# A graph layer over a dense adjacency: block 0 multiplies raw rows, read transposed, by centred weights

## What was changed

Block 0 without normalised rows.

Subtracting each row's mean and multiplying by `w12` is the same as multiplying the raw row by `w12` with its column means taken out. So the weights are centred once (a matmul with ones, a VectorE step), and `z_and_u` multiplies raw rows. These come already transposed, in a second layout `xt` of the input, 256 KB a group, through three buffers. The root of each row (`rsall`, kept for all rows) is applied by ScalarE in `z_hi` and by VectorE in `z_lo`, tile by tile, and to `u` in the residual. `u` is copied by ScalarE, without bias; the bias is added in `aggregate_copy`. The first loads come in another order.

```diff
+XT = 3
...
+        xts = hid[:, KH - XT:, :]
...
-        gbb = sb("gbb", [P, D], F32, one)
+        gbc = sb("gbc", [P, 1], F32, one)
+        rsall = sb("rsall", [P, N // P], F32, one)
...
+            def load_xt(g):
+                sp.dma_start(xts[:, g % XT, :], xt[g * P:(g + 1) * P, :]).then_inc(xt_in[g % XT], 16)
+
+            sp.dma_start(w12s[:], w12).then_inc(w12_in, 16)
+            sp.dma_start(cst[:], consts).then_inc(cst_in, 16)
             load_x(0, 0)
-            sp.dma_start(cst[:], consts).then_inc(cst_in, 16)
-            sp.dma_start(w12s[:], w12).then_inc(w12_in, 16)
-            for g in range(1, XS):
-                load_x(g, g)
             for c in range(NC):
                 load_chunk(0, c)
+                if 1 <= c + 1 < XS:
+                    load_x(c + 1, c + 1)
+                if c == 0:
+                    sp.dma_start(gbc[:], gnn_b).then_inc(gb_in, 16)
                 if c == RAW - 1:
 
                     sp.dma_start(w1raw, w1).then_inc(w1_in, 16)
...
                     sp.dma_start(gbias[:], bg).then_inc(w_in, 16)
                     sp.dma_start(wgs[:].rearrange("p k e -> p (k e)"), wg).then_inc(w_in, 16)
                     sp.dma_start(tok[:], tokens).then_inc(w_in, 16)
+                if XT <= c + 1 < NC:
+                    sp.wait_ge(zu_done, c + 1 - XT + 1)
+                    load_xt(c + 1)
                 g = c + XS
                 if g < NC:
-                    sp.wait_ge(xn_done, g - XS + 1)
+                    sp.wait_ge(bn_done, g - XS + 1)
                     load_x(g % XS, g)
 
             def block_loads(b, s, beside=None):
...
         @block.scalar
         def _(act):
-            def split_hi(b, c):
+            def split_hi(b, c, hs=range(HC)):
 
                 act.wait_ge(raw_in[c % RAW], (b * (NC // RAW) + c // RAW + 1) * 16)
-                for h in range(HC):
+                for h in hs:
                     j = c * HC + h
                     if not (isinstance(b, int) and b == 0 and j < HL):
                         act.wait_ge(part_done, b * NH + (j - HL + 1))
                     act.copy(hi[:, j % HL, :], raw[:, c % RAW, h, :]).then_inc(hi_done, 1)
 
-            def start_apply(g):
-                act.wait_ge(nm_done, g + 1)
-                if g >= 2:
-                    act.wait_ge(xnt_done, g - 1)
-                for t in range(BT):
-                    last = act.activation(xn[:, g % 2, t, :], xg[:, g % XS, t * D:(t + 1) * D], ACT.Identity,
-                                          bias=nm[:, g % 2, t:t + 1], scale=rs[:, g % 2, t:t + 1])
-                last.then_inc(xn_done, 1)
-
-            def turned_copy(g):
-                act.wait_ge(xnt_done, g + 1)
-                if g >= 1:
-                    act.wait_ge(zu_done, g)
-                act.copy(turned[:], ps[:, TB, :]).then_inc(turned_done, 1)
-
             def z_hi(g):
                 act.wait_ge(zu_done, g + 1)
-                act.copy(zh[:, g * BN:(g + 1) * BN].rearrange("p (t d) -> p t d", t=BT),
-                         ps[:, ZB[g % 2]:ZB[g % 2] + 2, :].rearrange("p a (b d) -> p (a b) d", b=4)[:, 1::2, :]
-                         ).then_inc(zh_done, 1)
-
-
-            start_apply(0)
-            act.dma_start(gbb[:], gnn_b.partition_broadcast(P)).then_inc(gb_in, 16)
-            turned_copy(0)
-            start_apply(1)
-            split_hi(0, 0)
+                act.wait_ge(rs_done, g + 1)
+                for t in range(BT):
+                    z = (t % 2) * 2 * D + D
+                    last = act.activation(zh[:, g * BN + t * D:g * BN + (t + 1) * D], ps[:, ZB[g % 2] + t // 2, z:z + D],
+                                          ACT.Identity, scale=rsall[:, g * BT + t:g * BT + t + 1])
+                last.then_inc(zh_done, 1)
+
+            def u_copy(g):
+
+                act.wait_ge(zl_done, g + 1)
+                act.copy(u[:, g * BN:(g + 1) * BN].rearrange("p (t d) -> p t d", t=BT),
+                         ps[:, ZB[g % 2]:ZB[g % 2] + 2, :].rearrange("p a (b d) -> p (a b) d", b=4)[:, 0::2, :]
+                         ).then_inc(u_done, 1)
+
+
+            for g in range(XT):
+                act.dma_start(xts[:, g, :], xt[g * P:(g + 1) * P, :]).then_inc(xt_in[g], 16)
+            split_hi(0, 0, [0])
             z_hi(0)
-            turned_copy(1)
-            start_apply(2)
-            start_apply(3)
-            for c in range(NC):
-                if c + 1 < NC:
-                    z_hi(c + 1)
-                if c + 2 < NC:
-                    turned_copy(c + 2)
-                if c + 1 < NC:
-                    split_hi(0, c + 1)
-                if c + 4 < NC:
-                    start_apply(c + 4)
+            split_hi(0, 0, [1])
+            u_copy(0)
+            for c in range(1, NC):
+                z_hi(c)
+                split_hi(0, c)
+                u_copy(c)
             act.wait_ge(w1_in, 16)
             act.copy(w1h[:], w1raw).then_inc(w1h_done, 1)
             act.wait_ge(w_in, 16 * 4)
+            act.wait_ge(gb_in, 16)
 
             def aggregate_copy(q, s):
 
                 act.wait_ge(part_done, q * NH + NH)
-                act.copy(turned[:], ps[:, AGG + s, :]).then_inc(agt_done, 1)
+                act.activation(turned[:], ps[:, AGG + s, :], ACT.Identity, bias=gbc[:]).then_inc(agt_done, 1)
 
...
-            def x_tile(g):
-                return lambda t: xg[:, g % XS, t * D:(t + 1) * D]
-
             def start_stats(g):
+
                 dve.wait_ge(xg_in[g % XS], 16 * (g // XS + 1))
-                ln_stats(g, x_tile(g), g % 2)
+                if g >= 2:
+                    dve.wait_ge(parts_done, g - 1)
+                ln_stats(g, lambda t: xg[:, g % XS, t * D:(t + 1) * D], g % 2)
 
             def z_lo(g):
 
                 dve.wait_ge(zh_done, g + 1)
-                zu = ps[:, ZB[g % 2]:ZB[g % 2] + 2, :].rearrange("p a (b d) -> p (a b) d", b=4)
-                sl = slice(g * BN, (g + 1) * BN)
-                nc.vector.tensor_tensor(zl[:, sl].rearrange("p (t d) -> p t d", t=BT), zu[:, 1::2, :],
-                                        zh[:, sl].bitcast(F32).rearrange("p (t d) -> p t d", t=BT),
-                                        ALU.subtract).then_inc(zl_done, 1)
-                if g == 0:
-                    dve.wait_ge(gb_in, 16)
-                nc.vector.tensor_tensor(u[:, sl].rearrange("p (t d) -> p t d", t=BT), zu[:, 0::2, :],
-                                        gbb[:].unsqueeze(1).to_broadcast([P, BT, D]), ALU.add).then_inc(u_done, 1)
-
-
+                for t in range(BT):
+                    sl = slice(g * BN + t * D, g * BN + (t + 1) * D)
+                    z = (t % 2) * 2 * D + D
+                    last = nc.vector.scalar_tensor_tensor(out=zl[:, sl], in0=ps[:, ZB[g % 2] + t // 2, z:z + D],
+                                                          scalar=rsall[:, g * BT + t:g * BT + t + 1],
+                                                          in1=zh[:, sl].bitcast(F32), op0=ALU.mult, op1=ALU.subtract)
+                last.then_inc(zl_done, 1)
+
+
+            dve.wait_ge(wsum_done, 1)
+            nc.vector.scalar_tensor_tensor(out=w12s[:], in0=ps[:, TB, 0:2 * D], scalar=-1.0 / D, in1=w12s[:],
+                                           op0=ALU.mult, op1=ALU.add).then_inc(wc_done, 1)
             start_stats(0)
-            dve.wait_ge(cst_in, 16)
+            start_stats(1)
             nc.vector.tensor_copy(tri[:], cst[:, C_TRI:C_TRI + P])
             nc.vector.tensor_copy(ones[:], cst[:, C_ONE:C_ONE + P])
             nc.vector.tensor_copy(run[:], cst[:, C_BASE:C_BASE + E + 1])
-            start_stats(1)
-            ln_scalars(0, 0)
             start_stats(2)
-            ln_scalars(1, 1)
-            start_stats(3)
-            ln_scalars(2, 0)
             split_lo(0, 0, [0])
             z_lo(0)
             split_lo(0, 0, [1])
-            start_stats(4)
-            ln_scalars(3, 1)
-            start_stats(5)
+            start_stats(3)
             for c in range(NC):
                 if c >= 1:
                     split_lo(0, c)
                 if c + 1 < NC:
                     z_lo(c + 1)
                 if c + 4 < NC:
-                    ln_scalars(c + 4, c % 2)
-                if c + 6 < NC:
-                    start_stats(c + 6)
+                    start_stats(c + 4)
             dve.wait_ge(w1h_done, 1)
             nc.vector.tensor_tensor(w1l[:], w1raw, w1h[:].bitcast(F32), ALU.subtract).then_inc(w1l_done, 1)
 
             def residual(q, s, bank=TB):
 
                 dve.wait_ge(ag_turned, q + 1)
-                nc.vector.tensor_tensor(pre[:], ps[:, bank, :], u[:, bass.ds(q * BN, BN)], ALU.add).then_inc(pre_done, 1)
+                for t in range(BT):
+                    last = nc.vector.scalar_tensor_tensor(out=pre[:, t * D:(t + 1) * D], in0=u[:, bass.ds(q * BN + t * D, D)],
+                                                          scalar=rsall[:, bass.ds(q * BT + t, 1)],
```

(73 more changed lines are left out.)

## What the kernel has to compute

```python
def reference(x, adj, gnn_weight, gnn_bias, W1, b1, Wg, bg, Wd, bd):
    n = layernorm(x)                      # (x - mean) / sqrt(var + 1e-5)
    x = x + relu(concat([n, adj @ n], -1) @ gnn_weight + gnn_bias)
    n = layernorm(x)
    H = gelu(n @ W1 + b1)                 # 512 wide
    probs = softmax(H @ Wg + bg)          # 8 experts
    e = argmax(probs)                     # each token: its best expert alone
    return x + probs[e] * (H @ Wd[e] + bd[e])
```

## Where the time went without the edit

| | |
|---|---|
| time, median of 3 runs | 981.41 us (980.62 to 981.89) |
| the profiled execution's own time; its span | 981.82 us; 980.0 us |
| PE, PEld busy share of the span | 98%, 81% |
| DVE, ACT, POOL busy share | 83%, 74%, 42% |
| HBM traffic over the span | 301 GB/s |
| granted TensorE clock, mean | 0.996 |

### Its profile

One profiled execution on the slowest core, in us unless ns is written; L12 is line 12 of the kernel. 1 busy time (PEld: TensorE's weight loads), 2 busy tenths in 40 slices (PEclk: granted clock), 3 DMA queues, 4 the chain that ended last, 5 costly groups with the idle time before them and its releaser, 6 DMA issues. The chain is left out here.

```text
span 980.0 us, 16319 instructions
## 1 busy us (share of the span) xinstructions
PE 955.8 (98%) x4984; PEld 794.3 (81%) x4985; DVE 809.0 (83%) x1358; ACT 729.0 (74%) x967; POOL 411.5 (42%) x446
## 2 busy tenths in 40 slices
PE   5999999999999999999999999999999999999995
PEld 4888887878787878787878787878787877999995
DVE  5988988888888888888888888888888898668663
ACT  5998787777777777777777777777777877554552
POOL 6550305252525252524242424343434335567754
PEclk9999999999999999999999999999999999999998
DMA  8876999999999999898989999999999987123320
GB/s 287 305 245 242 367 364 334 349 354 354 345 363 341 364 339 365 339 363 344 357 345 349 360 352 353 345 357 357 379 408 350 372 341 255 32 73 105 87 76 21
DMA packets 59402, 294.91 MB, mean 301 GB/s; under 512 B 8778, under 2 KB 19533, under 8 KB 26593
## 3 DMA queue, kind: packets, MB, share of 16 engines
q1 hardware_dynamic: 54864, 285.80, 78.4%
q0 software_dynamic: 4352, 8.53, 2.4%
q10 hardware_dynamic: 144, 0.07, 0.0%
HBM read 285.24 MB, written 9.65 MB: 301 GB/s over the span
## 5 line engine op out<-in xcount | busy, mean ns | idle before, releaser
L515 DVE TENSOR_TENSOR lo<-raw,hi 128x1024 fp32r<-128x1024 f32 x512 | 613.4, 1223 | 70.5 <-ACT hi L355 49.4
L355 ACT CAST hi<-raw 128x1024 fp32r<-128x1024 f32 x512 | 533.5, 1053 | 148.2 <-PE ps L993 137.8
L991 PE MATMUL ps<-hi,zh 128*128 128x512 f32 x1024 | 408.7, 399 | 1.4 <-DVE lo L515 1.3
L993 PE MATMUL ps<-hi,zl 128*128 128x512 f32 x1024 | 399.7, 390 | 0.0
L992 PE MATMUL ps<-lo,zh 128*128 128x512 f32 x1024 | 399.0, 390 | 0.0
L991 PEld LDWEIGHTS ps<-hi,zh 128*128 128x128 f32 x1024 | 192.5, 188 | 53.6 <-DVE lo L515 12.8
L993 PEld LDWEIGHTS ps<-hi,zl 128*128 128x128 f32 x1024 | 192.2, 188 | 41.3
L992 PEld LDWEIGHTS ps<-lo,zh 128*128 128x128 f32 x1024 | 192.6, 188 | 38.2
L912 POOL TENSOR_TENSOR ms<-st 128x4 f32<-128x4 f32 x32 | 22.7, 709 | 335.4 <-DVE st L522 313.4
L937 POOL DMA_INDIRECT buckets<-rows,slot x64 | 68.8, 1074 | 165.6 <-DVE slot L666 150.3
L928 POOL TENSOR_TENSOR ex<-cst,df 128x32 f32<-128x32 f32 x16 | 99.7, 6232 | 11.6 <-DVE df L633 11.6
(11 more groups left out here) (105 smaller groups left out, 743.1 us busy)
## 6 DMA issues: line engine op xcount, KB each, us to landing
raw<-in_adj SPq DMA_DIRECT2D x256, 1024.0 KB, 5.7
xg<-in_x SPq DMA_DIRECT2D x32, 256.0 KB, 4.8
u<-buckets SPq DMA_DIRECT2D x72, 66.0 KB
u<-in_wd SPq DMA_DIRECT2D x4, 512.0 KB, 8.0
out<-o,ids POOLq DMA_INDIRECT x72, 2.3
buckets<-rows,slot POOLq DMA_INDIRECT x64, 5.4
buckets<-padrows SPq DMA_DIRECT2D x9, 66.0 KB
u<-in_bd SPq DMA_DIRECT2D x1, 512.0 KB, 8.9
```

The source lines that it names most:

```text
L355: act.copy(hi[:, j % HL, :], raw[:, c % RAW, h, :]).then_inc(hi_done, 1)
L515: nc.vector.tensor_tensor(lo[:, j % HL, :], raw[:, c % RAW, h, :], hi[:, j % HL, :].bitcast(F32), ALU.subtract).then_inc(lo_done, 1)
L991: nc.tensor.matmul(dst, ah, bh, start=start, stop=False)
L993: return nc.tensor.matmul(dst, al, bh, start=False, stop=stop)
```

## Measured

Run time stayed within half a per cent, down by 0.22%.

The changed kernel takes 978.81 us (median of 10 runs, 977.68 to 979.43); the kernel before, run beside it, 981.05 us (980.62 to 981.89). The ratio is 0.9978 with a 95% interval of 0.9970 to 0.9985: 2.2 us faster, about a fifth of the forecast.

A forecast was written before the change was run, and what follows sets the result against it. The prediction took TensorE to bound block 0 and a chain to bound its start: 6 us from the transposes plus 5.4 from the start minus 1 for DMA, some 10.5 us, giving 971 us, range 966 to 977.

The forecast's parts named there:

- The chain: Start of block 0: constants by 4.5, weights centred by about 6.5, two z_and_u, first chunk at about 14.3; 5.4 us gained.
- the forecast's terms: Start of block 0: weights centred by about 6.5 us, then two z_and_u of 3.78 us each.
- the term: Start of block 0, TensorE: each of the two z_and_u, eight matmuls, was put at 3.78 us.

## Looking back

### Why the gain was a fifth of the forecast

The main cause: the change issued the rows that the statistics need behind the first adjacency chunks, and behind a wait of the loading engine, and at the start VectorE and then TensorE stood waiting for them. With the rows of the first four groups loaded ahead of the first chunk, and nothing else altered, the changed kernel took 973.84 us instead of 978.81, 6.8 us below the kernel before. The rows are then ahead of the chunk and of the wait at once; how much each of the two had cost was not taken apart. Of the 5.0 us between the two kernels the profiled executions show 2.9 at the first chunk, 0.9 in the first step, where the clock was then kept, 0.3 in the rest of block 0 and 1.0 behind it.

- *TensorE bounds block 0, and the transposes that go are worth 0.44 us a step.* Right in direction, a little too large. From the second chunk to the fourteenth, twelve steps took 54.65 us instead of 59.18, 0.38 each. What is missing is, by the rows of a step, a chain now as long as TensorE's own work; no run shortened it. Behind each `z_and_u` come ScalarE's scaling (1.14 us), VectorE's `zl` (1.13), the statistics (0.86) and a half split (1.21): the scaling began at 51.63 and the next chunk at 55.98, 4.35 us later. Steps of 4.63 and 4.49 us alternated.
- *The first chunk begins at about 14.3 instead of 19.73, worth 5.4 us.* This is the step that failed: it began at 18.11, worth 1.6 us. The chain listed the weights, the two `z_and_u`, the first adjacency chunk and the root, but not what VectorE had to finish first in its own order. The third group's statistics stood ahead of `zl`. Their rows were issued at 8.85 and were there at 15.0. Ahead of them the issuing engine, SyncE, had stood from 3.6 to 8.0 at the fifth group's rows, whose buffer was free only behind the first group's statistics, and had then issued these rows and a 1 MB chunk. TensorE was not late: the two `z_and_u` ended at 12.76, where the forecast's terms add up to 14.06. That is luck in the sizes: the weights were centred at 7.25 and not 6.5, and the sixteen matmuls took 5.51 us and not 7.56, as only the first of them ran at the slow rate from which the term was read (the last nine took 2.36). With only the third group's statistics moved back, the first chunk began at 13.84, but VectorE then stood at the fourth group's rows until 19.1, and the time was 978.94 us: nothing gained. Of the two edits, only the one to the load order gained anything. The Trainium skill (DMA: Bandwidth & Descriptors, section "Queues, rings and completion order") says that each DMA engine takes a ring's descriptors in the order of the ring. The trace agrees: the chunk issued at 2.11 was split at 9.49, and the rows issued just behind it, at 2.58, were used at 10.15; with the rows issued first, the third group's were used at 9.26 and the chunk at 11.81.
- *Not in the forecast: the clock that TensorE lost in this wait.* In the 5.34 us in which it idled before the first chunk, its granted clock went from 1.00 to its lower level (0.77 mean from 15 to 20 us), and the first step took 5.80 us. With matmuls of no use put into that gap the clock stayed at 1.00, the step took 4.48, and the kernel 977.11 us. The Trainium skill (TensorE: Matmul & The Clock Gate, section "What's actually happening") names 1.2 GHz for an idle array and 2.4 for a busy one; the trace agrees, with 512-column matmuls 0.43 and 0.23 us apart. What is lost varies: over the ten runs of the changed kernel the mean granted clock was 0.992 to 0.995, and those at 0.992 took 979.05 to 979.43 us, those at 0.995 977.68 to 978.64.
- *The extra traffic of block 0 costs about 1 us, by a smaller lead of the loads behind it.* Not borne out. With the 13 later loads of transposed rows (3.4 MB) left out, so that later groups multiply an earlier group's rows, the kernel took 978.24 us, within the scatter of 978.81, and the way from the second chunk to block 1 took 65.97 us for 65.99. A part of the cost behind block 0, and with rows first nearly all of its 0.9 us, has another source: the residual on VectorE, four scaled pieces of 1.12 us together for one addition of 0.68. With rows first, making it one addition again (without the root) brought block 1 from 48.40 to 47.97 us, block 15 from 52.31 to 51.88, and the kernel from 973.84 to 972.61. The blocks between did not change.
- *ScalarE and VectorE stay below 4.5 us a step.* Their own work did, at 3.8 and 4.3 us in the rows of a step, but added in a row behind `z_and_u` it did not, as above.

The account of the profiled pair: 1.6 us at the first chunk, the same at the second, 6.1 at the fourteenth, 5.7 where block 1 begins, 3.8 in the span, 3.4 in the time; the medians differ by 2.2. The 0.4 us between the fourteenth chunk and block 1 go at the sixteenth, which waited 0.85 us for VectorE's split where it had waited 0.46. Of the 1.9 us lost behind block 0, block 1 and block 15 make 0.3 and 0.5, and blocks 3 and 4 another 0.4 and 0.1 (49.72 and 49.44 us for 49.30). With rows first all blocks between took 49.3 us; what delayed blocks 3 and 4 was not tried. The time beyond the span grew in every run, from 1.8 us to 2.2 or 2.3; what that is was not tried either.

With rows first the gain in the medians is 6.8 us of the 10 forecast. Its profiled execution comes closer to the forecast: the span is 8.8 us shorter than that of the kernel before. What is missing is the first chunk at 15.2 instead of 14.3 (0.9), the steps of block 0 (0.8, as 5.2 us came where 6 were forecast) and the time beyond the span (0.5); behind block 0 it lost 0.9 us, where 1.0 had been taken off. That leaves 8.3 us for the profiled pair. The rest, 1.5 us, is where the two executions lie in their scatter: that of before 1.2 us above the median of the runs beside rows first, that of rows first 0.3 below its own.

### What to carry to other kernels

When a change shortens a chain, go through every engine that the chain passes in the engine's own order, the one that issues the loads too, and ask of each instruction ahead of yours where its data comes from and when it was issued; an in-order engine makes a late load of later work a wait of the present. Where the DMA engines are full at the start, the order of the loads is part of the critical path: here it paid to put small loads that VectorE waits for ahead of a large one. Work moved off the bounding engine has to be added up as a chain, not only per engine.

### What the runs showed of the hardware

In the first 20 us of the changed kernel, with the DMA engines full from 5 us on (a share of 0.97 to 1.04), a load of 256 KB of rows took 3.5 to 5.3 us to land, and 6.1 to 7.5 where it was issued just behind a 1 MB chunk. An operation on 512 columns, split into four pieces of 128 with a scale for each row, cost VectorE 1.12 us for 0.68 and ScalarE 1.14 us for 0.57 to 0.59. The four normalising activations of 128 columns, which read the rows from SBUF and not from PSUM, had taken 1.65 us.
